# Graph network with a sheaf layer: loop hints, and work moved off VectorE in the last stage

**Profile.** How to read it: one execution, slowest core, us unless ns; L and a number is a source line. 1 busy time by engine, 2 the same in 40 slices (tenths; PEclk the granted TensorE clock), 3 DMA queues, 4 the chain that set the end, 5 groups by cost and what they waited for, 6 DMA issues and landing times. The chain is left out here.

```text
span 22859.3 us, 454151 instructions
## 1 busy us (share of the span) xinstructions
PE 12185.8 (53%) x150121; PEld 9256.5 (40%) x150122; DVE 16169.0 (71%) x28642; ACT 3653.4 (16%) x15192; POOL 8121.8 (36%) x11695
## 2 busy tenths in 40 slices
PE   0121111111111112166679997665666699999998
PEld 0010111111110101144458885444444577777776
DVE  3464555555454545599988888998999677777777
ACT  2111111111111111100000000000000233333333
POOL 2434333333334343366610003665666111111111
PEclk9999999999999999999989998888999777788777
DMA  6111111111111111133322223333333211111112
GB/s 156 36 57 40 53 42 52 42 52 48 46 47 46 53 41 52 61 142 142 142 101 109 109 110 117 146 143 132 144 142 146 63 67 65 71 67 70 71 65 64
DMA packets 1010731, 1915.12 MB, mean 84 GB/s; under 512 B 707273, under 2 KB 867995, under 8 KB 933627
## 3 DMA queue, kind: packets, MB, share of 16 engines
q1 hardware_dynamic: 888541, 1859.33, 22.8%
q0 software_dynamic: 118912, 40.44, 1.2%
q10 hardware_dynamic: 2078, 0.15, 0.0%
HBM read 1451.40 MB, written 448.09 MB: 83 GB/s over the span
## 5 line engine op out<-in xcount | busy, mean ns | idle before, releaser
L610 POOL DMA_INDIRECT rec<-sort_ring,sort_idx x3584 | 3573.7, 997 | 6008.3 <-DVE sort_idx L776 4143.2
L1155 DVE TENSOR_TENSOR e_full<-e_got,e_st 128x3840 bf16<-128x3840 f32 x1179 | 4859.1, 4150 | 204.8 <-PE e_got L1069 161.0
L1081 PE MATMUL e_acc<-e_full,e_st 128*128 128x384 bf16 (+1 forms) x11760 | 2402.2, 357 | 1815.8 <-DVE e_full L1155 1815.8
L690 PE MATMUL sort_ps_rows<-ident_h,sort_code 128*128 128x128 f16 x7840 | 1174.0, 308 | 2323.6 <-DVE sort_made L821 1768.2
L661 PE MATMUL sort_ps_count<-sort_hot,upper_b 128*128 x468 | 208.3, 445 | 3838.4 <-issue 2450.2
L1081 PEld LDWEIGHTS e_acc<-e_full,e_st 128*128 128x128 fp8e4 x11760 | 1138.4, 103 | 2662.2 <-issue 2121.4
L1051 POOL TENSOR_SCALAR e_lo<-iota_b,e_src_lo 128x128 bf16<-128x128 bf16 x3234 | 1961.8, 607 | 0.0
L724 DVE TENSOR_TENSOR sort_hot<-sort_keys,sort_row 128x320 f32 x468 | 231.3, 494 | 2414.0 <-issue 1202.6
L821 DVE TENSOR_SCALAR sort_made<-sort_ps_rows,code_of 128x512 fp8e4<-128x512 f32 (+1 forms) x2940 | 1904.9, 728 | 2.5 <-PE sort_ps_rows L690 1.9
L1282 PE MATMUL e_acc<-e_outer,e_sel 128*128 128x272 f32 x7840 | 1895.2, 397 | 3.9 <-DVE e_outer L1350 3.9
L690 PEld LDWEIGHTS sort_ps_rows<-ident_h,sort_code 128*128 128x128 f16 x7840 | 683.1, 132 | 2810.1 <-DVE sort_made L821 1996.6
(11 more groups left out here) (437 smaller groups left out, 22962.9 us busy)
## 6 DMA issues: line engine op xcount, KB each, us to landing
e_st<-stream SPq DMA_DIRECT2D x297, 2568.0 KB, 9.1
stream<-sort_made SPq DMA_DIRECT2D x98, 2568.0 KB, 7.6
sheaf_st<-stream SPq DMA_DIRECT2D x99, 2528.0 KB, 9.3
e_st<-stream SPq DMA_DIRECT2D x99, 1888.0 KB, 7.3
sheaf_st<-tail SPq DMA_DIRECT2D x99, 660.0 KB, 10.6
tail<-sort_made SPq DMA_DIRECT2D x98, 660.0 KB, 9.5
rec<-sort_ring,sort_idx POOLq DMA_INDIRECT x3584
rec<-wide_zero SPq DMA_DIRECT2D x4, 10500.0 KB, 61.4
```

The source lines that it names most:

```text
L610: nc.gpsimd.indirect_dma_start(out=rec[q], out_offset=bass.IndirectOffsetOnAxis(ap=idx[:, s, q, c:c + 1], axis=0), in_=ring[:, s, q, c, :] ...
L690: last = mm(ps_rows[:, n & 1, k, :], code[:, h, n // (NT // 4), j:j + 1].to_broadcast([P, P]), m.ident_h[:, :], start=True, stop=True)
L1081: last = mm(acc[h][:, 0:cols_all], now[:, ST_SEL + j * P:ST_SEL + (j + 1) * P], full[q & 1][:, n, :], start=j == 0, stop=j == NT - 1)
L1155: v.tensor_tensor(full[q & 1][:, :, 0:cols].rearrange("p j (t c) -> p j t c", t=TYPES), got[q & 1][:, 0:BATCH * 3 * D].rearrange("p (j c) ...
```

**Starting point.**

| what | before |
|---|---|
| time, median of three runs (lowest to highest) | 22,939.61 us (22,881.75 to 22,994.31) |
| profiled execution, its span | 22,861.08 us, 22,859.3 us |
| TensorE, VectorE, ScalarE, GpSimd busy over the span | 53%, 71%, 16%, 36% |
| granted TensorE clock, mean of the span | 0.924 of full |
| granted TensorE clock, 17,900 to 20,300 us (in the last stage) | 0.79 |
| VectorE and TensorE busy in the same 2,400 us | 1,836.5 us and 2,178.7 us |
| GpSimd in the last stage, mean of one: `rest` (L1773), low part (L1767) | 922 ns, 795 ns |

**Task.**

```python
def reflection(a, b):
    h = jax.nn.relu(jnp.concatenate([a, b], axis=1) @ W1.T + b1)
    return h @ W2.T + b2
def householder(v):
    vn = v / jnp.maximum(jnp.linalg.norm(v, axis=1, keepdims=True), 1e-12)
    return jnp.eye(d, dtype=v.dtype)[None] - 2.0 * vn[:, :, None] * vn[:, None, :]
F_s = householder(reflection(xs, xd))
F_d = householder(reflection(xd, xs))
L_sd = -jnp.einsum('eki,ekj->eij', F_s, F_d)
...
msg_s = coef[:, None] * jnp.einsum('eij,ej->ei', L_sd, xd)
msg_d = coef[:, None] * jnp.einsum('eji,ej->ei', L_sd, xs)
out = x - jnp.zeros_like(x).at[src].add(msg_s) - jnp.zeros_like(x).at[dst].add(msg_d)
```

**Change tried.** The loops of the passes by kind and by attribute, of the sheaf layer's pass over spilled edges and of the last stage are made with a hint for their back edge (19 loops in the program text; one is shown). The loops of the load, of the sort and of the other spill passes stay as they are. In the last stage GpSimd writes the last three one-hots of each batch, with a semaphore of its own that the scatter also waits for. ScalarE squares the reflection vectors out of PSUM, and `prods` has two buffers.

```diff
-                with pe.Fori(0, BLOCKS, 2) as pair:
+                with nc.Fori(0, BLOCKS, 2, engines=[pe.engine], hint_back_edge=True) as pair:
...
+    BY_POOL = 3
...
-        prods = sb("prods", [P, BT, 7, D])
+        prods = [sb(f"prods{n}", [P, BT, 7, D]) for n in range(2)]
...
+                def transposed_hots(n, q, h, k):
+                    pool.wait_ge(summed, n + 1)
+                    pool.sem_inc(pool_passed, 1)
+                    code = st[h][:, ST_CODE // 2:ST_SELT // 2].bitcast(F32)
+                    for c in range(BT - BY_POOL, BT):
+                        j = q * BT + c
+                        if j < GROUPS:
+                            last = g.tensor_scalar(hot_t[k][:, c, :], codes[:, :], code[:, j:j + 1], None, ALU.is_equal)
+                    last.then_inc(pool_hots, 1)
...
                     for n in range(2 * NB):
                         low(b * NB + n, n & 1)
                         middle(b * NB + n, 1 - (n & 1))
+                        if n % NB == 0:
+                            pool.wait_ge(st_in[n // NB], b * 16 + 32)
+                        transposed_hots(b * NB + n, n % NB, n // NB, n & 1)
...
                 def take_v(n, k):
                     act.wait_ge(hid_read, n * 2 + 4)
+                    nc.scalar.activation(prods[k][:, :, 0:2, :], ps_v.rearrange("p (k n d) -> p k n d", n=2, d=D), ACT.Square)
                     nc.scalar.copy(v_sb[k][:, :, :, :].rearrange("p k n d -> p (k n d)"), ps_v).then_inc(v_taken, 1)
...
                     pe.wait_ge(split_ready, n + 1)
                     pe.wait_ge(hot_ready, n + 1)
+                    pe.wait_ge(pool_hots, n + 1)
...
-                    v.tensor_tensor(prods[:, :, 0:2, :], vv[:, :, :, :], vv[:, :, :, :], ALU.mult)
-                    v.tensor_tensor(prods[:, :, 2, :], vv[:, :, 0, :], vv[:, :, 1, :], ALU.mult)
+                    v.tensor_tensor(prods[k][:, :, 2, :], vv[:, :, 0, :], vv[:, :, 1, :], ALU.mult)
...
                 def transposed_hots(n, q, h, k):
                     dve.wait_ge(summed, n + 1)
                     code = st[h][:, ST_CODE // 2:ST_SELT // 2].bitcast(F32)
-                    for c in range(BT):
+                    for c in range(BT - BY_POOL):
```

More of the change, by code:

```diff
@@ L1024, in _ @@
                     load_extra(h, h)
-                with sp.Fori(0, BLOCKS - 2, 2) as pair:
+                with nc.Fori(0, BLOCKS - 2, 2, engines=[sp.engine], hint_back_edge=True) as pair:
                     b = nc.s_assert_within(pair, 0, BLOCKS - 4, skip_runtime_bounds_check_because=EVEN)
@@ L1039, in _ @@
                 g = nc.gpsimd
-                with pool.Fori(0, BLOCKS, 2) as pair:
+                with nc.Fori(0, BLOCKS, 2, engines=[pool.engine], hint_back_edge=True) as pair:
                     b = nc.s_assert_within(pair, 0, BLOCKS - 2, skip_runtime_bounds_check_because=EVEN)
@@ L1132, in _ @@
                 nc.scalar.copy(own_rows[:, 0, :, :], m.own48[:, 0, :, :]).then_inc(rows_ready, 1)
-                with act.Fori(0, BLOCKS + 1) as b:
+                with nc.Fori(0, BLOCKS + 1, engines=[act.engine], hint_back_edge=True) as b:
                     act.wait_ge(own_turned, b + 1)
@@ L1185, in _ @@
                 expand(0, 0, 0)
-                with dve.Fori(0, BLOCKS, 2) as pair:
+                with nc.Fori(0, BLOCKS, 2, engines=[dve.engine], hint_back_edge=True) as pair:
                     b = nc.s_assert_within(pair, 0, BLOCKS - 2, skip_runtime_bounds_check_because=EVEN)
@@ L1243, in _ @@
                     load_extra(h, h)
-                with sp.Fori(0, QUADS - 1) as n:
+                with nc.Fori(0, QUADS - 1, engines=[sp.engine], hint_back_edge=True) as n:
                     b = n * Q
@@ L1560, in _ @@
                 for k in range(Q):
-                    with sp.Fori(n[k], n[k + 1]) as i:
+                    with nc.Fori(n[k], n[k + 1], engines=[sp.engine], hint_back_edge=True) as i:
                         sp.wait_ge(out_ready, i + 1)
@@ L1569, in _ @@
                 n = total(pool)
-                with pool.Fori(0, n) as i:
+                with nc.Fori(0, n, engines=[pool.engine], hint_back_edge=True) as i:
                     pool.wait_ge(idx_ready, i + 1)
@@ L1589, in _ @@
                 n = total(pe)
-                with pe.Fori(0, n) as i:
+                with nc.Fori(0, n, engines=[pe.engine], hint_back_edge=True) as i:
                     pe.wait_ge(ids_ready, i + 1)
@@ L1612, in _ @@
                 act.wait_ge(ones_made, 1)
-                with act.Fori(0, n) as i:
+                with nc.Fori(0, n, engines=[act.engine], hint_back_edge=True) as i:
                     act.wait_ge(turned, i + 1)
@@ L1629, in _ @@
                 v.memset(x_t[:, :, :], 1.0).then_inc(ones_made, 1)
-                with dve.Fori(0, n) as i:
+                with nc.Fori(0, n, engines=[dve.engine], hint_back_edge=True) as i:
                     done = [0]
@@ L1727, in slot_sheaf_pass @@
          hi_ready, rest_ready, mid_ready, split_ready, hot_ready, summed, finished, side_ready, zeroed, closed, step, passed,
-         pe_passed, dve_passed) = (
+         pe_passed, dve_passed, pool_hots, pool_passed) = (
             sem(n) for n in (
                 "parts_made", "turned", "xt_ready", "xt_read", "hid_in_psum", "hid_ready", "hid_read", "scale_ready", "xx_taken", "v_taken", "msg_ready", "hi_ready", "rest_ready", "mid_ready", "split_ready", "hot_ready", "summed",
-                "finished", "side_ready", "zeroed", "closed", "step", "passed", "pe_passed", "dve_passed"))
+                "finished", "side_ready", "zeroed", "closed", "step", "passed", "pe_passed", "dve_passed", "pool_hots",
+                "pool_passed"))
         LINKS = 10
@@ L1779, in _ @@
                 pool.wait_ge(zeroed, 3)
+                pool.wait_ge(parts_made, PARTS)
+                pool.sem_inc(pool_hots, 2)
                 g.memset(rest[0][:, :, :, :], 0.0).then_inc(rest_ready, 1)
-                with pool.Fori(0, BLOCKS, 2) as pair:
+                with nc.Fori(0, BLOCKS, 2, engines=[pool.engine], hint_back_edge=True) as pair:
                     b = nc.s_assert_within(pair, 0, BLOCKS - 2, skip_runtime_bounds_check_because=EVEN)
@@ L1827, in _ @@
                 take_hidden(0, 0)
-                with act.Fori(0, BLOCKS, 2) as pair:
+                with nc.Fori(0, BLOCKS, 2, engines=[act.engine], hint_back_edge=True) as pair:
                     b0 = nc.s_assert_within(pair, 0, BLOCKS - 2, skip_runtime_bounds_check_because=EVEN)
@@ L2034, in compute @@
                     vv = v_sb[k]
-                    v.tensor_tensor(prods[:, :, 0:2, :], vv[:, :, :, :], vv[:, :, :, :], ALU.mult)
-                    v.tensor_tensor(prods[:, :, 2, :], vv[:, :, 0, :], vv[:, :, 1, :], ALU.mult)
+                    v.tensor_tensor(prods[k][:, :, 2, :], vv[:, :, 0, :], vv[:, :, 1, :], ALU.mult)
                     dve.wait_ge(xx_taken, n + 1)
                     for c in range(2):
-                        last = v.tensor_tensor(prods[:, :, 3 + 2 * c:5 + 2 * c, :], vv[:, :, :, :],
+                        last = v.tensor_tensor(prods[k][:, :, 3 + 2 * c:5 + 2 * c, :], vv[:, :, :, :],
                                                xx[k][:, :, c:c + 1, :].to_broadcast([P, BT, 2, D]), ALU.mult)
                     need(note(last))
-                    need(note(v.tensor_reduce(dots[:, :, :], prods[:, :, :, :], AX.X, ALU.add)))
+                    need(note(v.tensor_reduce(dots[:, :, :], prods[k][:, :, :, :], AX.X, ALU.add)))
                     need(note(v.tensor_scalar(inv[:, :, :], dots[:, :, 0:2], 0.5, 0.5e-24, ALU.mult, ALU.max)))
```

**After the run.** The kernel now needs 1.0% more time.

The changed kernel took 23,170.15 us, median of ten runs (23,044.31 to 23,293.31); the kernel before, in ten runs beside it, took 22,939.85 us (22,881.75 to 22,994.31). The ratio is 1.0101, with a 95% interval of 1.0078 to 1.0125: slower by about 230 us. The profiled execution has a span of 23,122.0 us against 22,859.3 us.

A forecast was written before the change was run, and what follows sets the result against it. VectorE was taken to bound the last stage inside a turn, TensorE's issue waits its end. Hints 200 to 390 us, passes by kind 100, VectorE's relief 120: 420 to 610 less; forecast 470 less, 22,470 us, range 22,150 to 22,800.

The forecast's parts named there:

- VectorE loses three of eight one-hots ... and the squares: 1.1 us of a batch's 7.90: Last stage: VectorE sheds 3/8 of 1.92 us of one-hots and 0.41 us of squares per batch.
- the forecast's 0.61 to 1.82 us: Last stage: GpSimd's time per 384-element one-hot; three at most 5.5 us, beside 1.7 us of splitting, under 7.9 us.
- I count only 0.4 us for some six batches a turn: 120 us: Last stage: gain counted from VectorE's 1.1 us relief per batch, as TensorE is already about 95% busy there.
- The back-edge hint should remove the first of the two waits and perhaps the second: 200 to 390 us: Last stage's loop end: TensorE's 3.4 and 2.4 us waits; 4 to 8 of VectorE's 8.83 us saved in 49 turns.
- In the passes by kind ... half of that, 100 us, should go: Three passes by kind: VectorE's 204.8 us wait before expansions, mostly for a gather starting late after a loop jump, halves.
- TensorE's lower clock ... may take some of it back: TensorE's lower clock, already seen outside loop ends, may reduce the summed gain of 420 to 610 us; 470 us forecast.
- The strongest way to the other side: Last stage: GpSimd's one-hots delay the low part, round 8.9 instead of 7.9 us; useless hints, about 23,300 us; slower 0.04.

**Why the prediction was wrong.**

The forecast was 22,470 us, 470 us faster; the change made the kernel about 230 us slower. The main cause is the part that was to relieve VectorE: three of eight one-hots per batch on GpSimd. With that part alone the kernel took 23,292 us against 22,917 us, 375 us more; with the rest of the change and without it, 22,839 us, 78 us less.

The one-hots cost this in two ways. Without hints they lengthened the nine batches inside a turn from 9.20 to 10.12 us, some 400 us over the stage, and hardly the batch at the loop end (16.64 and 16.87 us): this is the way through VectorE and the clock, told next. With hints and squares in place they lengthened the stage by 250 us, of which 177 us lie in the batch at the loop end (10.90 to 14.58 us), where a wait of TensorE, which the hint removes while GpSimd makes no one-hots, is back, and 72 us in the other batches. So in the changed kernel the larger share of what they cost lies at that wait. Which line of the edit brings it back no run shows.

**The step that failed: "VectorE loses three of eight one-hots ... and the squares: 1.1 us of a batch's 7.90".** GpSimd's work was priced on GpSimd alone, 1.7 us of splitting and at most 5.5 us of one-hots under 7.9 us, and it did fit there: a one-hot took 1.36 us, inside the forecast's 0.61 to 1.82 us. What it does to VectorE was left out. VectorE's own one-hots took 308 ns where GpSimd was idle and 522 ns where it worked, and its busy time per batch stayed at 7.59 us (7.63 before), although it had a sixth fewer instructions to do (20.4 a batch instead of 24.2). The relief by the squares was lost as well: with ScalarE's square alone VectorE was busy for 0.28 us a batch less, but waited 0.26 us more for the copy that ScalarE makes behind the square. Two runs measured the two sides apart. With the three one-hots left out, so that nobody made them, VectorE fell to 7.04 us a batch and the kernel to 22,428 us, 548 us less. With the three added on GpSimd, while VectorE still made its eight and nothing waited for GpSimd's, VectorE rose to 8.62 us a batch and the kernel to 23,519 us, 544 us more; the batches wholly at TensorE's full clock grew by as much as VectorE, from 8.12 to 9.15 us. The trace of the kernel before had a sign of it: of its some 3,815 one-hots in the stage the 275 that ran beside GpSimd took 540 ns in the mean and the others 311 ns, and the forecast makes no use of it.

The Trainium skill (SBUF — State Buffer, "Who interferes with whom") says that VectorE shares one pair of SBUF ports with GpSimd, and that a VectorE instruction with two SBUF inputs contends with a GpSimd instruction that reads SBUF, that one in a two-port mode, such as `tensor_scalar` can enter, contends with GpSimd, and that a reduction never does. The trace agrees in the main: the one-hots (`tensor_scalar`) and most two-input products grew, up to 522 ns for one of 175 ns, and the reduction took 1,086 ns beside GpSimd in all kernels; but the products of `v_sb` and `xx` took 413 ns in the mean beside GpSimd and 418 ns alone. No run tells the ports from another cause by which GpSimd's instructions could lengthen VectorE's. The page also says that the second one blocks until the first has finished. That doesn't show: GpSimd's one-hots last 1.24 us and more in the trace, whose spans on GpSimd are rough, but no one-hot of VectorE took longer than 818 ns, some 0.5 us over its time alone.

**The size of VectorE's share: "I count only 0.4 us for some six batches a turn: 120 us", since TensorE was about 95% busy.** Too small. With the three one-hots left out the gain was 548 us for about 0.6 us of VectorE. A part of it is the batch at the full clock: among the batches throughout which TensorE had 2.4 GHz, the mean from one start to the next was 7.59 us then, 8.12 us before and 8.30 us in the changed kernel. The rest came with the clock: 0.85 of 2.4 GHz in the stage, 0.79 before, 0.73 in the changed kernel. Batches wholly at 1.2 GHz took about 12.4 us. That the changed kernel's batches at the full clock are longer than before isn't VectorE's busy time (7.59 and 7.63 us), but its wait for ScalarE's copy behind the square: 0.33 us instead of 0.11 in the mean of these batches.

So the 208 us that the stage lost can be added up, as an estimate. TensorE was at 1.2 GHz for 2,017 of 4,862 us before and for 2,737 of 5,070 us after, 720 us more; a batch of 12.4 us there does what 8.3 us do at full clock, so that costs about a third, 240 us. (The executions of the kernel before bear out the third: 26 of them lie between 22,808 us at a mean clock of 0.927 and 23,061 us at 0.914, and a straight line through them gives 0.34 us for each us at 1.2 GHz.) The 0.18 us on each batch at the full clock, over half of 490 batches, is 40 to 50 us. The loop ends give back 2.1 us in 48 turns, 100 us. That makes 180 to 190 us; some 20 us stay unexplained.

In the kernel before the clock was at half behind a loop end at which TensorE stood still (0.50 from 19,920 to 19,925 us, after 0.68 us of work in the 5 us ahead), but it also fell in the middle of a turn, where TensorE was busy for 4.47 us of the 5 us ahead and 4.79 us of these 5 (0.63 from 19,985 us, and 0.50 for 15 us behind it). The Trainium skill (TensorE: Matmul & The Clock Gate, Part 1) says that the throttled state is the default and that activity releases it. The runs fit it only in part. In the four kernels without hints or squares, the longer VectorE was busy in a batch, the lower was the clock (0.85, 0.79, 0.71, 0.69 at 7.04, 7.63, 7.87, 8.62 us). But three others had 0.74 at 7.34 us (squares alone), 7.41 us (hints and squares) and 7.72 us (hints alone): so less work on VectorE doesn't by itself bring a higher clock. No run changed TensorE's activity alone, so the cause of the clock stays open.

**"The back-edge hint should remove the first of the two waits and perhaps the second: 200 to 390 us".** The size at the loop end was right where nothing else was changed, the worth was not. With the hints alone both waits went and the batch at the loop end fell from 16.64 to 10.98 us, some 270 us over the stage; the kernel got only 70 us faster, since the clock in the stage fell to 0.74 and the other batches grew from 9.20 to 9.76 us. In the changed kernel only the second wait went: the first was still 3.4 us, 48 times, and the batch at the loop end took 14.58 us. With hints and squares, but no one-hots on GpSimd, both went, so it is the one-hots' part of the edit that keeps the first; how isn't settled (the loop of TensorE has a semaphore wait more per scatter with it). The Trainium skill (Runtime: NRT & Kernel Launch, "Instruction fetch mechanics") says that a taken branch to code outside the engine's instruction memory stalls for a fetch of it, and the trace agrees: the waits at the loop end, 3.4 and 2.4 us without a hint, hold one packet of 16 KB of instructions each (94 of 95 waits), and these packets number 655 before, 608 in the changed kernel and 560 with the hints alone, some 48 fewer for each wait gone from 48 turns.

**"In the passes by kind ... half of that, 100 us, should go".** Nothing went: VectorE waited 213.4 us before its expansions in the changed kernel, 207.5 us with the hints alone and 204.8 us before. So that wait isn't one that the hint removes.

**The clause "TensorE's lower clock ... may take some of it back"** named the right thing at too small a size. **The strongest way to the other side** came near in time (about 23,300 us with useless hints; the one-hots alone took 23,292 us), but by luck: it let the scatter wait for GpSimd, and TensorE waited for GpSimd nowhere in the changed kernel's last stage, and with the one-hots alone for 4.0 us in all.

**What to carry to other kernels.**

Work moved from VectorE to GpSimd is not taken off VectorE until a run shows it: look in the trace how long VectorE's instructions of each kind take beside GpSimd and alone, and price the move by that. Two cheap kernels bound such a move before it is built: leave the work out (what can be gained), and add it on the new engine with nobody reading it (what it costs there). A stall that is removed on TensorE needn't be worth its length: the hints took some 270 us from the loop ends and the kernel gained 70 us, while the granted clock fell. Read the clock of the stage beside the wait. And parts that are each measured alone may act on each other: the same hint removed two waits without the one-hots on GpSimd and one with them.

**What the runs showed of the hardware that wasn't expected.**

GpSimd slowed VectorE, though the trace lists no wait of VectorE on GpSimd: 1.0 us of each batch, with three GpSimd instructions of 1.33 us. The reduction (1,086 ns) and the reciprocal (253 ns), which have one input, kept their time beside it, and so did `xx`, with one input in PSUM (411 ns beside, 424 ns alone).

The granted clock of the last stage lay between 0.69 and 0.85 in eight kernels whose TensorE work is the same, but for a few instructions. All three parts of the change, each by itself, lowered it (0.71, 0.74, 0.74 against 0.79); only leaving the three one-hots out, with nobody making them, raised it. Less work on VectorE alone didn't: with the squares on ScalarE it was busy for 7.34 us a batch instead of 7.63, at 0.74.

A stall for instructions at a loop's end shows in the count of instruction packets: 655, 608 and 560 of 16 KB with two waits a turn, one and none.
